# A fused GNN layer on eight cores: square root for the LayerNorm on ScalarE, the message bias on VectorE, gate weights fetched after the filter weights

## The chip, the cores and the metric

One Trainium2 chip, all eight NeuronCores, each with its own four of the 32 batches and no talk between them. The metric is device time in microseconds (us) of the slowest core. PE is TensorE's matmuls, DVE is VectorE, ACT is ScalarE, POOL is GpSimd, SP the engine that issues most of the DMAs.

## The reference

```python
h = relu(layernorm(x))                     # x: 32 x 256 nodes x 128 channels, float32
c = relu(bn1(conv1(h)))                    # 1-tap, 128 -> 128
x_conv = relu(bn2(conv2(c)) + h)           # 17 taps along the nodes
s = h @ w_se.T + b_se                      # 3 numbers per node
A = exp(-|s_n - s_m|^2) * adj              # 256 x 256 per batch
msg = relu(h @ w_msg.T + b_msg)
x_nmp = A @ msg
gi = concat([x_conv, x_nmp]) @ w_ih.T + b_ih;  gh = h @ w_hh.T + b_hh
r, z = sigmoid(gi_r + gh_r), sigmoid(gi_z + gh_z)
out = x + (1 - z) * tanh(gi_n + r * gh_n) + z * h
```

LayerNorm needs, per node, the mean and 1/sqrt(variance + 1e-5).

## The kernel before, in words

A core holds 1024 tokens as eight tiles of 128 tokens by 128 channels (`xt`), in two halves of four. Everything fits in on-chip memory, and each engine's program is one straight list written by hand; engines meet at semaphores, so an engine does its list in order and whatever stands behind a waiting instruction waits too.

The head: `x_tok` lands in four groups. DVE takes statistics (L355), joins them to mean and variance (L361, `mom_done`), adds the epsilon (L365), and POOL raises it to the power -1/2 (L216, `rstd`). Five of the eight tiles are normalised by DVE (`norm_apply`, L369), three by ACT (`centre`, `scaled`). PE transposes four tiles into a bank (L611), ACT evacuates them with Relu as `h` (`h_evac`, L244), and PE runs conv1 (L616), the messages (L626) and the three-number product (L635). Ahead of that, 17 matmuls on a tile of ones (`warm`, L602) keep PE busy while the data is on its way.

The message bias: the accumulation of `messages` is opened by `message_bias` (L619), a matmul of ones with two rows that hold the bias split in two parts, which DVE prepares from a 1 KB transfer (L442 to L447). ACT evacuates with Relu (L261).

The middle: the 17-tap filter over four interleaved phases of the nodes. Operands that go through the fast float32r format are split in a high part (ACT copies) and a low part (DVE subtracts: `low`, L382), and each product is three matmuls (`split_group`, L592). The first filter groups run in plain float32 (L597) on sums of taps that DVE makes (`tap_sum`, L385) and on `dif0` (L474). After it: `distances` (L653), Exp on ACT (`affinity`, L253), product with the mask on DVE (L389), the second filter, `aggregate` (L597), and on DVE `own_sum`, `pair_sum` (L528, L535) and `content_lo` (L541), which give the content input `xc` of the gates.

The gates: reset, candidate and update products of 128x512 or 128x256 (L592), each from three sources, hidden (`HID`), content (`CON`, waits `xcl_done`) and aggregate (`AGG`, waits `agl_done`). Then Tanh on ACT and four pieces of the last elementwise work on DVE (L412, L418), each sent out by SP.

SP's list of DMAs: two groups of x, `first` (small weights and vectors), `w2` (filter weights), `wg` (gate weights), then behind `s_w2` the mask and the residual. A table load of ACT is not in the source; the build puts one ahead of the first activation, at the place in ACT's list where that stands.

## Time and profile before

| | |
|---|---|
| median of 2 runs | 52.99 us (52.95 to 53.03) |
| the profiled execution | 52.97 us |
| its span, slowest core (core 7) | 50.9 us |
| spans of cores 0 to 7 | 50.4, 50.3, 50.9, 50.8, 50.4, 50.5, 50.5, 50.9 us |
| mean granted clock of the cores | 0.992, 0.998, 0.981, 1.000, 0.998, 1.000, 0.996, 1.000 |
| busy in the span: PE, DVE, ACT, POOL | 45.2 (89%), 40.5 (80%), 25.1 (49%), 4.7 us (9%) |

The span is the time from the first to the last instruction of a core; 2.07 us of the profiled execution lie outside it. Times in rows are counted from the start of the span. Busy times of PE contain overlap of pipelined matmuls, so the starts of rows, not their lengths, tell PE's pace.

### The profile page before, as it was taken

To read this page: it belongs to the slowest core of one execution; us is meant where nothing else is said; L and a number is where in the kernel's file an instruction comes from. 1 tells how busy PE (TensorE), PEld (TensorE's weight loads), DVE (VectorE), ACT (ScalarE), POOL (GpSimd) and SP (SyncE) were. 2 spreads that over 40 slices of the span, in tenths; PEclk is the share of its full clock that TensorE was granted. 3 is DMA by queue.
4 is the path that set the end of the run, shared out by engine and by line. 5 is a ranking of instruction groups with operands and counts; after the bars stand their busy time and mean duration, and the time that the engine had idled before them with its cause. 6 is when DMAs were issued, how large, how long until landed. Compare 5 with 4: busy or idle time off the path is not lost.

```text
span 50.9 us, 802 instructions; the slowest of 8 cores (50.3 to 50.9 us)
## 1 busy us (share of the span) xinstructions
PE 45.2 (89%) x282; PEld 39.2 (77%) x282; DVE 40.5 (80%) x100; ACT 25.1 (49%) x45; POOL 4.7 (9%) x14
## 2 busy tenths in 40 slices
PE   1999967999999999999999999999999999999000
PEld 1999854592888888899987999988887878998000
DVE  3207999989999999999999799999592494899810
ACT  0270566265999994899101940435405505753300
POOL 4400477900000000000000000000000000000000
PEclk9999999999999999999999999999999999999975
DMA  0397978866899500000000000000000000001441
GB/s 0 91 338 120 151 246 319 314 260 114 303 393 341 126 23 0 0 0 0 0 0 0 0 0 0 13 0 0 0 0 0 0 0 0 0 0 64 142 155 52
DMA packets 1879, 4.53 MB, mean 89 GB/s; under 512 B 210, under 2 KB 1364, under 8 KB 1620
## 3 DMA queue, kind: packets, MB, share of 16 engines
q1 hardware_dynamic: 1584, 4.23, 27.2%
q10 hardware_dynamic: 292, 0.26, 1.6%
q8 instruction: 2, 0.03, 0.3%
q14 instruction: 1, 0.01, 0.0%
HBM read 3.97 MB, written 0.52 MB: 88 GB/s over the span
## 4 chain that ended last, share of the span: by engine, by line
PE 76%; DVE 10%; DMA 7%; ACT 1%; issue 1%; DVEq 0%
PE bank L592 44%; PE bank L597 19%; DMA xt<-x_tok 7%; PE bank L626 4%; PE bank L616 3%; DVE stats L355 3%; PE bank L653 2%; DVE moments L361 2%; PE bank L619 1%; PE bank L635 1%; DVE xt L369 1%; ACT tz L284 1%; PE bank L611 1%; DVE cand L412 1%; DVE final L418 1%
## 5 line engine op out<-in xcount | busy, mean ns | idle before, releaser
L602 PE MATMUL bank<-ones 128*128 128x128 f32 x34 | 6.0, 350 | 1.5 <-DVE ones L420 1.0
L602 PEld LDWEIGHTS bank<-ones 128*128 128x128 f32 x34 | 5.6, 260 | 1.7 <-DVE ones L420 1.0
L592 PE MATMUL bank<-xa_hi,wa_hi 128*128 128x256 f32 x14 | 4.0, 285 | 0.0
L592 PE MATMUL bank<-xa_lo,wa_hi 128*128 128x256 f32 x14 | 4.0, 285 | 0.0
L592 PE MATMUL bank<-xa_hi,wa_lo 128*128 128x256 f32 x14 | 4.0, 284 | 0.0
L597 PE MATMUL bank<-dif,w_sum 128*128 128x256 f32 x16 | 3.8, 379 | 0.0
L253 ACT ACTIVATE bank<-bank 128x512 f32<-128x512 f32 x4 | 2.1, 590 | 3.4 <-PE bank L653 3.4
L597 PE MATMUL bank<-mask,msg 128*128 128x256 f32 x16 | 3.6, 379 | 0.0
L355 DVE BATCH_NORM_STATS2 stats<-xt 128x6 f32<-128x128 f32 x8 | 1.7, 281 | 2.3 <-DMA xt<-x_tok 2.3
L592 PE MATMUL bank<-xb_hi,wb_hi 128*128 128x256 f32 x12 | 3.5, 294 | 0.0
L592 PE MATMUL bank<-xb_hi,wb_lo 128*128 128x256 f32 x12 | 3.4, 286 | 0.0
L592 PE MATMUL bank<-xb_lo,wb_hi 128*128 128x256 f32 x12 | 3.4, 285 | 0.0
L597 PEld LDWEIGHTS bank<-dif,w_sum 128*128 128x128 f32 x16 | 2.9, 189 | 0.4
L597 PEld LDWEIGHTS bank<-mask,msg 128*128 128x128 f32 x16 | 3.0, 190 | 0.4
L592 PE MATMUL bank<-h_hi,wg_hi 128*128 128x512 f32 (+1 forms) x8 | 3.1, 386 | 0.0
L257 ACT ACTIVATE xc_hi<-xc 128x512 fp32r<-128x512 f32 x2 | 1.3, 632 | 3.5 <-DVE xc L535 3.5
L274 ACT ACTIVATE tr<-bank,bias_c 128x512 f32<-128x512 f32 x2 | 1.4, 688 | 2.9 <-PE bank L592 2.9
L395 DVE SCALAR_TENSOR_TENSOR tr<-tr,ghn 128x512 f32<-128x512 f32 x2 | 1.4, 692 | 1.7 <-ACT tr L274 1.7
L389 DVE TENSOR_TENSOR mask<-bank,mask 128x512 f32<-128x512 f32 x4 | 2.5, 683 | 0.3 <-ACT bank L253 0.3
L592 PE MATMUL bank<-h_lo,wg_hi 128*128 128x512 f32 (+1 forms) x8 | 2.7, 340 | 0.0
L592 PE MATMUL bank<-xc_hi,wg_lo 128*128 128x512 f32 (+1 forms) x8 | 2.7, 340 | 0.0
L592 PE MATMUL bank<-agg_hi,wg_lo 128*128 128x512 f32 (+1 forms) x8 | 2.7, 339 | 0.0
(127 smaller groups left out, 126.4 us busy)
## 6 DMA issues: line engine op xcount, KB each, us to landing
w_raw<-w SPq DMA_DIRECT2D x1, 1088.0 KB, 9.1
mask<-mask_t SPq DMA_DIRECT2D x1, 1024.0 KB, 5.8
wg_raw<-wg SPq DMA_DIRECT2D x1, 576.0 KB, 10.0
...
```

Source lines behind the costliest of these rows:

```text
L253: act.activation(bank[B_DIST[b]][:], bank[B_DIST[b]][:], ACT.Exp).then_inc(exp_done, 1)
L257: act.activation(xc_hi[:, halves(2 - c)], xc[:, halves(2 - c)], ACT.Relu).then_inc(xch_done, 1)
L274: act.activation(tr[:, halves(1 - c)], bank[B_R[c]][:], ACT.Tanh, bias=bias_c[:, 2:3], scale=0.5)\
L355: last = dve.bn_stats(stats[:, t], xt[:, t])
L361: last = dve.bn_aggr(moments[:, t], stats[:, t])
L389: dve.tensor_tensor(mask[:, b], bank[B_DIST[b]][:], mask[:, b], ALU.mult).then_inc(aff_done, 1)
L395: dve.scalar_tensor_tensor(tr[:, at], tr[:, at], 1.0, ghn[:, at], ALU.add, ALU.mult).then_inc(rg_done, 1)
L592: last = pe.matmul(out_, w, x, start=first and q == 0, stop=last_ and q == len(pairs) - 1)
L597: last = pe.matmul(out_, w, x, start=q == 0, stop=q == len(terms) - 1)
L602: pe.matmul(bank[B_WARM][:, 0:P], ones[:], ones[:], start=True, stop=True)
L616: pe.matmul(bank[B_CONV1[k]][:], w1_sb, h[:, halves(k)], start=True, stop=True).then_inc(c1_mm, 1)
L626: last = pe.matmul(o[:, i], h[:, j * HALF + b * P:j * HALF + (b + 1) * P], wm_sb, start=False, stop=i == HALF_TILES - 1)
```

## The change

- LayerNorm: ACT takes Sqrt of the variance with the epsilon as its bias (`deviation`), DVE takes the reciprocal (`norm_scale`). POOL's two power operations and DVE's two additions go. DVE normalises tiles 0, 1, 2 before it looks at the last group of x; ACT keeps one tile of each half (3 and 7).
- The message bias goes from PE to DVE: a full 128x128 tile of bias rows is fetched, the messages are evacuated without Relu (ACT, Copy), DVE adds the bias to each half (L552) after `p_sum`, ACT applies Relu (L332), and `aggregate` waits for that (`relu_done`). The preparation of the two bias rows goes.
- Transfers: `wg` is issued behind `s_w2`, the bias tile after it, mask and residual behind `s_wg`. The hidden part of the gate weights is split later, on ACT after `xa_hi`, on DVE after `xa_lo`.
- Order on DVE: the constants of the batch norms (`scale_c`, `bias_c`) behind `h_hi_part(0)` and `h_lo_part(0)`; `h_lo_part(1)` and `dif0` ahead of the tap sums; the second `base_sum` behind the affinities.
- Order on PE: 13 warm-up matmuls at the start become 9 and four later ones become four in other places; the hidden products of both resets and of the first two update pieces come before the aggregate ones.

ACT's list at the LayerNorm of the first tiles, before (`[waits ...]` names the semaphores on which the instruction waits):

```order
L231 DMA xt<-x_tok 128x256 x2
L233 DMA brow<-bias_rows 2x128 [waits brow_zero]
L236 ACT_TABLE_LOAD
L236 ACTIVATE xt<-xt,minus_mean 128x128 [waits mean_done]
L236 ACTIVATE xt<-xt,minus_mean 128x128
L240 ACTIVATE xt<-xt,rstd 128x128 [waits ctr_done,rstd_done]
L240 ACTIVATE xt<-xt,rstd 128x128 [waits ctr_done]
```

and now:

```order
L225 DMA xt<-x_tok 128x256 x2
L229 ACT_TABLE_LOAD [waits mom_done]
L229 ACTIVATE std<-moments,eps 128x4 [waits eps_set]
L233 ACTIVATE xt<-xt,minus_mean 128x128 [waits mean_done]
L237 ACTIVATE xt<-xt,rstd 128x128 [waits ctr_done,rstd_done]
L241 ACTIVATE h<-bank 128x512 [waits tr_done]
L229 ACTIVATE std<-moments,eps 128x4 [waits mom_done]
```

The table load stood behind the DMA issues and waited for nothing; it now stands behind the wait for the first moments, and the Sqrt of the second half stands behind the evacuation of the first.

ACT's list ahead of the exponentials, before (`bank` of L253 is the distances of a batch):

```order
L333 ACTIVATE xb_hi<-pair_cd 128x544 [waits pcd_done]
L335 ACTIVATE wb_hi<-w_sum 128x512 [waits s13_done]
L336 ACTIVATE wg_hi<-wg_raw 128x768
L253 ACTIVATE bank<-bank 128x512 [waits di_mm] x4
L257 ACTIVATE xc_hi<-xc 128x512 [waits xc_done] x2
```

and now:

```order
L328 ACTIVATE wb_hi<-w_sum 128x512 [waits s13_done]
L329 ACTIVATE wg_hi<-wg_raw 128x768
L332 ACTIVATE msg<-msg 128x512 [waits mb_done] x2
L250 ACT_TABLE_LOAD
L250 ACTIVATE bank<-bank 128x512 [waits di_mm] x4
L254 ACTIVATE xc_hi<-xc 128x512 [waits xc_done] x2
```

Two Relus that wait for DVE's bias additions and a second table load now stand ahead of the exponentials.

PE's list in the gates, before (banks 4 and 5 are the two halves of the reset gate, 3 and 1 the first two pieces of the update gate):

```order
L592 MATMUL bank4<-xc_hi,wg_hi 128x512 [waits xcl_done,wg_lo_done]
L592 MATMUL bank4<-xc_lo,wg_hi 128x512
L592 MATMUL bank4<-xc_hi,wg_lo 128x512
L592 MATMUL bank5<-h_hi,wg_hi 128x512
L592 MATMUL bank5<-h_lo,wg_hi 128x512
L592 MATMUL bank5<-h_hi,wg_lo 128x512
L592 MATMUL bank4<-agg_hi,wg_hi 128x512 [waits agl_done]
```

and now:

```order
L588 MATMUL bank5<-xc_hi,wg_hi 128x512 [waits xcl_done]
L588 MATMUL bank5<-xc_lo,wg_hi 128x512
L588 MATMUL bank5<-xc_hi,wg_lo 128x512
L588 MATMUL bank3<-h_hi,wg_hi 128x256
L588 MATMUL bank3<-h_lo,wg_hi 128x256
L588 MATMUL bank3<-h_hi,wg_lo 128x256
L588 MATMUL bank1<-h_hi,wg_hi 128x256
L588 MATMUL bank1<-h_lo,wg_hi 128x256
L588 MATMUL bank1<-h_hi,wg_lo 128x256
L588 MATMUL bank4<-agg_hi,wg_hi 128x512 [waits agl_done]
```

Both hidden reset products (six matmuls) now stand ahead of the first content product, and the six update matmuls, which stood behind the candidate products, stand ahead of the aggregate products.

The diff, cut to its core:

```diff
@@ -30,7 +30,7 @@
-WARM_UP, WARM_STATS, WARM_VAR, WARM_RSTD = 13, 1, 1, 2
+WARM_UP, WARM_STATS, WARM_MOMENTS, WARM_H = 9, 1, 2, 1
...
@@ -187,8 +184,10 @@
                 sp.dma_start(xt[:, at], x_tok[g]).then_inc(s_x[g], 16)
             sp.dma_start(first_sb[:], first).then_inc(s_first, 16)
             sp.dma_start(w2_raw[:], w2).then_inc(s_w2, 16)
+            sp.wait_ge(s_w2, 16)
             sp.dma_start(wg_raw[:], wg).then_inc(s_wg, 16)
-            sp.wait_ge(s_w2, 16)
+            sp.dma_start(bias_m[:], bias_rows).then_inc(s_row, 16)
+            sp.wait_ge(s_wg, 16)
             sp.dma_start(mask[:], mask_t).then_inc(s_mask, 16)
             sp.dma_start(res[:], x_chan).then_inc(s_res, 16)
             for q, at in enumerate(PIECES):
...
@@ -208,14 +207,9 @@
-            minus_half1 = minus_half[:].unsqueeze(2)
             pool.wait_ge(half_set, 1)
-            for k in range(2):
-                at = half_tiles(k)
-                pool.wait_ge(var_done, k + 1)
-                pool.tensor_tensor(rstd[:, at], var_eps[:, at], minus_half1[:, at], ALU.pow).then_inc(rstd_done, 1)
             pool.wait_ge(affine_chain, 1)
-            pool.tensor_tensor(scale_c[:], tmp_c[:], minus_half[:, 0:2], ALU.pow).then_inc(scale_pow, 1)
+            pool.tensor_tensor(scale_c[:], tmp_c[:], minus_half[:], ALU.pow).then_inc(scale_pow, 1)
...
@@ -229,8 +223,11 @@
-            act.wait_ge(brow_zero, 1)
-            act.dma_start(brow[0:2], bias_rows).then_inc(s_row, 16)
+
+            def deviation(k):
+                act.wait_ge(mom_done, k + 1)
+                act.activation(std[:, half_tiles(k)], moments[:, half_tiles(k), 1:2], ACT.Sqrt, bias=eps[:])\
+                    .then_inc(std_done, 1)
...
@@ -258,7 +255,7 @@
-                act.activation(msg[:, half_tiles(q)], message_lot(q), ACT.Relu).then_inc(ms_act, 1)
+                act.activation(msg[:, half_tiles(q)], message_lot(q), ACT.Copy).then_inc(ms_act, 1)
...
@@ -284,18 +281,14 @@
-            act.wait_ge(mean_done, 1)
-            centre(2)
-            centre(3)
-            act.wait_ge(rstd_done, 1)
-            scaled(2, 1)
-            scaled(3, 2)
-            act.wait_ge(mean_done, 2)
-            centre(7)
-            h_evac(0)
-            act.wait_ge(rstd_done, 2)
-            scaled(7, 3)
-            h_evac(1)
+            act.wait_ge(eps_set, 1)
+            for k in range(2):
+                deviation(k)
+                act.wait_ge(mean_done, k + 1)
+                centre(HALF_TILES * k + 3)
+                act.wait_ge(rstd_done, k + 1)
+                scaled(HALF_TILES * k + 3, k + 1)
+                h_evac(k)
...
@@ -304,8 +297,6 @@
             messages_evac(0)
-            act.wait_ge(s_wg, 16)
-            act.activation(wg_hi[:, HID], wg_raw[:, HID], ACT.Copy).then_inc(wg_hi_done, 1)
...
@@ -317,6 +308,8 @@
             act.activation(flat(xa_hi[:, 1:3]), flat(pair_ab[:]), ACT.Copy).then_inc(xa_hi_done, 1)
+            act.wait_ge(s_wg, 16)
+            act.activation(wg_hi[:, HID], wg_raw[:, HID], ACT.Copy).then_inc(wg_hi_done, 1)
             act.wait_ge(s_w2, 16)
...
@@ -334,6 +327,9 @@
             act.activation(wg_hi[:, CON:AGG + 1], wg_raw[:, CON:AGG + 1], ACT.Copy).then_inc(wg_hi_done, 1)
+            for q in range(2):
+                act.wait_ge(mb_done, q + 1)
+                act.activation(msg[:, half_tiles(q)], msg[:, half_tiles(q)], ACT.Relu).then_inc(relu_done, 1)
             for b in range(CORE_B):
...
@@ -362,8 +358,12 @@
                 at = half_tiles(k)
-                dve.tensor_scalar(var_eps[:, at], moments[:, at, 1:2], EPS, None, ALU.add).then_inc(var_done, 1)
                 dve.tensor_scalar(minus_mean[:, at], moments[:, at, 0:1], -1.0, None, ALU.mult).then_inc(mean_done, 1)
+
+            def norm_scale(k):
+                dve.wait_ge(std_done, k + 1)
+                dve.reciprocal(rstd[:, half_tiles(k)], std[:, half_tiles(k)]).then_inc(rstd_done, 1)
+                dve.wait_ge(rstd_done, k + 1)
...
@@ -426,32 +426,25 @@
-            dve.wait_ge(ones_set, 1)
-            dve.tensor_copy(ones_r[:], ones[:]).then_inc(ones_r_set, 1)
 
             norm_stats(0)
             norm_stats(1)
             norm_moments(0)
             norm_stats(2)
+            norm_scale(0)
+            for t in (0, 1, 2):
+                norm_apply(t)
             norm_stats(3)
             norm_moments(1)
-            dve.wait_ge(rstd_done, 1)
-            norm_apply(0)
-            norm_apply(1)
-            dve.wait_ge(s_row, 16)
-            dve.tensor_copy(brow_hi[:], brow[:]).then_inc(brow_hi_done, 1)
-            dve.wait_ge(brow_hi_done, 1)
-            dve.tensor_scalar(brow_low_row[:], brow_hi[:].bitcast(f32), ident[:, 1:2], None, ALU.mult)\
-                .then_inc(brow_low_done, 1)
-            dve.wait_ge(brow_low_done, 1)
-            dve.tensor_tensor(brow_parts[:], brow[:], brow_low_row[:], ALU.subtract).then_inc(bias_set, 1)
             dve.wait_ge(s_first, 16)
             dve.tensor_scalar(tmp_c[:], vcol[:, V_V1:V_V2 + 1:4], EPS, None, ALU.add).then_inc(affine_chain, 1)
             dve.tensor_tensor(bias_c[:, 2:4], vcol[:, V_IR:V_IZ + 1], vcol[:, V_HR:V_HZ + 1], ALU.add)\
                 .then_inc(affine_chain, 1)
-            dve.wait_ge(rstd_done, 2)
+            norm_scale(1)
             for t in (4, 5, 6):
                 norm_apply(t)
+            h_hi_part(0)
+            h_lo_part(0)
             dve.wait_ge(scale_pow, 1)
             dve.tensor_tensor(scale_c[:], scale_c[:], vcol[:, V_G1:V_G2 + 1:4], ALU.mult).then_inc(affine_chain, 1)
             dve.tensor_copy(bias_c[:, 4:5], vcol[:, V_IN:V_IN + 1])
...
@@ -462,16 +455,15 @@
 
-            h_hi_part(0)
-            h_lo_part(0)
             h_hi_part(1)
+            h_lo_part(1)
+            dve.wait_ge(pad_set, 1)
+            dve.wait_ge(c1_act, 1)
+            dve.tensor_tensor(dif0[:], shifted(c1[:, 0], UC), twice(c1[:, 1, :, 0:UC]), ALU.subtract).then_inc(d0_done, 1)
 
             dve.wait_ge(s_w2, 16)
             tap_sum(S01, 0, 1, s01_done)
             tap_sum(S23, 2, 3, s23_done)
...
@@ -481,15 +473,14 @@
-            h_lo_part(1)
-            dve.wait_ge(wg_hi_done, 1)
-            low(wg_lo[:, HID], wg_raw[:, HID], wg_hi[:, HID]).then_inc(wg_lo_done, 1)
             dve.wait_ge(xa_hi_done, 1)
             low(xa_lo[:, 0], dif_ab[:, 1, :, 0:UC], xa_hi[:, 0]).then_inc(xa_lo_done, 1)
             dve.wait_ge(wa_hi_done, 1)
             low(wa_lo[:, 0:4], w2_sum[:, S02], wa_hi[:, 0:4]).then_inc(wa_lo_done, 1)
             dve.wait_ge(xa_hi_done, 2)
             low(flat(xa_lo[:, 1:3]), flat(pair_ab[:]), flat(xa_hi[:, 1:3])).then_inc(xa_lo_done, 1)
+            dve.wait_ge(wg_hi_done, 1)
+            low(wg_lo[:, HID], wg_raw[:, HID], wg_hi[:, HID]).then_inc(wg_lo_done, 1)
             dve.wait_ge(wa_hi_done, 2)
             low(wa_lo[:, 4:NW1], w2_raw[:, 0:TAPS:2], wa_hi[:, 4:NW1]).then_inc(wa_lo_done, 1)
 
...
@@ -555,13 +546,18 @@
+            dve.wait_ge(s_row, 16)
+            for q in range(2):
+                dve.wait_ge(ms_act, q + 1)
+                dve.tensor_tensor(msg[:, half_tiles(q)], msg[:, half_tiles(q)],
+                                  bias_m[:].unsqueeze(1).to_broadcast([P, HALF_TILES, P]), ALU.add).then_inc(mb_done, 1)
             dve.wait_ge(wg_hi_done, 2)
             low(wg_lo[:, CON:AGG + 1], wg_raw[:, CON:AGG + 1], wg_hi[:, CON:AGG + 1]).then_inc(wg_lo_done, 1)
             base_sum(1)
-            base_sum(2)
             dve.wait_ge(s_mask, 16)
             for b in range(CORE_B):
                 affinity(b)
+            base_sum(2)
...
@@ -656,6 +648,7 @@
             def aggregate(b):
+                pe.wait_ge(relu_done, b // 2 + 1)
                 pe.wait_ge(aff_done, b + 1)
...
@@ -673,19 +666,14 @@
             warm(WARM_STATS)
-            pe.wait_ge(var_done, 1)
-            warm(WARM_VAR)
-            pe.wait_ge(rstd_done, 1)
-            warm(WARM_RSTD)
+            pe.wait_ge(mom_done, 1)
+            warm(WARM_MOMENTS)
             pe.wait_ge(ident_set, 1)
-            transpose_x(0, 2)
-            pe.wait_ge(ones_r_set, 1)
-            pe.wait_ge(bias_set, 1)
-            for q in range(2):
-                message_bias(q)
+            transpose_x(0)
+            warm(WARM_H)
             pe.wait_ge(s_first, 16)
             conv1(0)
-            transpose_x(1, 1)
+            transpose_x(1)
             for q in range(2):
                 messages(q, 0)
             conv1(1)
...
@@ -746,21 +734,23 @@
 
-            reset_part(0, HID, hid, first=True)
+            for c in range(2):
+                reset_part(c, HID, hid, first=True)
             pe.wait_ge(wg_lo_done, 2)
-            pe.wait_ge(xcl_done, 1)
-            reset_part(0, CON, con)
-            reset_part(1, HID, hid, first=True)
+            for c in range(2):
+                pe.wait_ge(xcl_done, c + 1)
+                reset_part(c, CON, con)
+            for q in (0, 1):
+                update_part(q, HID, hid, first=True)
             pe.wait_ge(agl_done, 2)
-            reset_part(0, AGG, agg, last_=True).then_inc(r_mm, 1)
-            pe.wait_ge(xcl_done, 2)
-            reset_part(1, CON, con)
-            reset_part(1, AGG, agg, last_=True).then_inc(r_mm, 1)
+            for c in range(2):
+                reset_part(c, AGG, agg, last_=True).then_inc(r_mm, 1)
             for c in range(2):
                 cand_part(c, CON, con, first=True)
                 cand_part(c, AGG, agg, last_=True).then_inc(in_mm, 1)
             for q in range(len(PIECES)):
-                update_part(q, HID, hid, first=True)
+                if q > 1:
+                    update_part(q, HID, hid, first=True)
                 update_part(q, CON, con)
                 update_part(q, AGG, agg, last_=True).then_inc(z_mm, 1)
 
...
@@ -797,7 +787,7 @@
-        "bias_rows": np.broadcast_to(a["b_msg"], (2, P)),
+        "bias_rows": np.broadcast_to(a["b_msg"], (P, P)),
```

## Rows read from the trace of the kernel before

**Rows 1.** The page: the chain that ended last, its share by engine.

```profile
PE 76%; DVE 10%; DMA 7%; ACT 1%; issue 1%; DVEq 0%
```

**Rows 2.** Timeline of the matmuls, 0 to 15 us: start, us, engine, line, operation.

```profile
1.04 6.91 PE L602 MATMUL bank<-ones 128*128 128x128 f32 x34 [1.04 <-DVE ones L420]
...
14.00 1.25 PE L597 MATMUL bank<-dif,w_sum 128*128 128x256 f32 x5
```

**Rows 3.** Timeline of all engines, 0 to 14 us.

```profile
2.26 1.28 ACT L236 ACT_TABLE_LOAD   x1 [2.26 <-issue]
...
4.67 0.38 DVE L361 BATCH_NORM_AGGREGATE moments<-stats 128x2 f32<-128x6 f32 x4
...
5.41 1.03 POOL L216 TENSOR_TENSOR rstd<-var_eps,minus_half 128x4 f32<-128x4 f32 x1 [3.28 <-DVE var_eps L365]
...
7.07 0.39 ACT L236 ACTIVATE xt<-xt,minus_mean 128x128 f32<-128x128 f32 x1
...
8.13 0.85 DVE L369 TENSOR_SCALAR xt<-xt,moments,rstd 128x128 f32<-128x128 f32 x3
...
8.42 0.60 ACT L244 ACTIVATE h<-bank 128x512 f32<-128x512 f32 x1 [0.96 <-PE bank L611]
...
9.06 0.16 DVE L456 TENSOR_TENSOR scale_c<-scale_c,first_sb 128x2 f32<-128x2 f32 x1
...
9.53 0.18 DVE L463 TENSOR_TENSOR bias_c<-first_sb,tmp_c 128x2 f32<-128x2 f32 x1
...
10.73 0.60 ACT L244 ACTIVATE h<-bank 128x512 f32<-128x512 f32 x1 [1.43 <-PE bank L611]
...
11.36 0.43 DVE L374 CAST h_hi<-h 128x512 fp32r<-128x512 f32 x1 [0.58 <-ACT h L244]
...
11.71 1.29 DVE L385 TENSOR_TENSOR w_sum<-w_raw 128x512 f32<-128x512 f32 x2
...
12.91 0.72 DVE L474 TENSOR_TENSOR dif<-c 128x544 f32<-128x544 f32 x1
```

**Rows 4.** Timeline of VectorE, 14 to 30 us.

```profile
18.70 1.35 DVE L382 TENSOR_TENSOR wa_lo<-w_raw,wa_hi 128x1152 fp32r<-128x1152 f32 x1
...
25.43 0.75 DVE L556 SCALAR_TENSOR_TENSOR p_sum<-bank,scale_c,p_own 128x512 f32<-128x512 f32 x1
26.09 0.95 DVE L382 TENSOR_TENSOR wg_lo<-wg_raw,wg_hi 128x768 fp32r<-128x768 f32 x1
26.96 1.29 DVE L521 TENSOR_TENSOR base<-p_sum,h 128x512 f32<-128x512 f32 x2
```

**Rows 5.** Timeline of all engines, 14 to 36 us.

```profile
27.87 2.05 ACT L253 ACTIVATE bank<-bank 128x512 f32<-128x512 f32 x4 [3.36 <-PE bank L653]
...
28.55 2.48 DVE L389 TENSOR_TENSOR mask<-bank,mask 128x512 f32<-128x512 f32 x4 [0.30 <-ACT bank L253]
...
30.95 0.74 DVE L528 SCALAR_TENSOR_TENSOR base<-bank,scale_c,base 128x512 f32<-128x512 f32 x1
...
33.98 1.48 DVE L541 SCALAR_TENSOR_TENSOR xc_lo<-xc,xc_hi 128x512 fp32r<-128x512 f32 x2
```

**Rows 6.** Timeline of the gates' matmuls and of the end, 35 to 49 us.

```profile
35.57 0.59 PE L592 MATMUL bank<-h_hi,wg_hi 128*128 128x512 f32 x1
...
42.51 0.40 PE L592 MATMUL bank<-agg_hi,wg_lo 128*128 128x512 f32 x1
...
44.49 0.69 DVE L406 TENSOR_TENSOR cand<-cand,h 128x512 f32<-128x512 f32 x1 [0.19 <-ACT cand L279]
...
48.24 0.43 DVE L418 SCALAR_TENSOR_TENSOR final<-cand,res 128x256 f32<-128x256 f32 x1
```

**Rows 7.** Core 2, timeline of VectorE, 4 to 6 us.

```profile
5.02 0.38 DVE L361 BATCH_NORM_AGGREGATE moments<-stats 128x2 f32<-128x6 f32 x4
```

**Rows 8.** DMA issues by tile: KB, us from issue to landing.

```profile
w_raw<-w SPq DMA_DIRECT2D x1, 1088.0 KB, 8.5
wg_raw<-wg SPq DMA_DIRECT2D x1, 576.0 KB, 9.8
```

More of the change, by code:

```diff
@@ L79, in gnn_layer @@
         stats, moments = sb("stats", [P, TILES, 6]), sb("moments", [P, TILES, 2])
-        var_eps, rstd = sb("var_eps", [P, TILES, 1]), sb("rstd", [P, TILES, 1])
+        std, rstd, eps = sb("std", [P, TILES, 1]), sb("rstd", [P, TILES, 1]), sb("eps", [P, 1])
         minus_mean = sb("minus_mean", [P, TILES, 1])
@@ L420, in _ @@
             dve.memset(ones[:], 1.0).then_inc(ones_set, 1)
[L421 removed]
+            dve.memset(eps[:], EPS).then_inc(eps_set, 1)
             dve.memset(c1[:, :, :, 0:PAD], 0.0)
@@ L471, in _ @@
             tap_sum(S23, 2, 3, s23_done)
-            dve.wait_ge(pad_set, 1)
-            dve.wait_ge(c1_act, 1)
-            dve.tensor_tensor(dif0[:], shifted(c1[:, 0], UC), twice(c1[:, 1, :, 0:UC]), ALU.subtract).then_inc(d0_done, 1)
             dve.wait_ge(s01_done, 1)
@@ L616, in conv1 @@
                 pe.matmul(bank[B_CONV1[k]][:], w1_sb, h[:, halves(k)], start=True, stop=True).then_inc(c1_mm, 1)
-            def message_bias(q):
-                pe.matmul(message_lot(q), ones_r[:], brow_parts[:].unsqueeze(1).to_broadcast([P, HALF_TILES, P]),
-                          start=True, stop=False)
             def messages(q, j):
@@ L625, in messages @@
                     b = (HALF_TILES * q + i) // MT
-                    last = pe.matmul(o[:, i], h[:, j * HALF + b * P:j * HALF + (b + 1) * P], wm_sb, start=False,
-                                     stop=i == HALF_TILES - 1)
+                    last = pe.matmul(o[:, i], h[:, j * HALF + b * P:j * HALF + (b + 1) * P], wm_sb, start=True,
+                                     stop=True)
                 if j == MT - 1:
```

27 lines of the change are left out of this document (12 added, 15 removed).

## The prediction

> **What bounds the kernel now.** I read the chain that ended last first: it is PE for 76% of the span, DVE for 10% and ACT for 1% [rows 1]. The reader is to see that PE, once it has `h`, has no hole: the first filter group starts at 14.00 [rows 2] and the gates at 35.57 [rows 6], and the matmuls between follow one another. Then I looked at the two ends of the chain in the timeline.
>
> The head. On core 7 the moments of the first half are done at 4.67 + 0.38 = 5.05. POOL's power ends at 5.41 + 1.03 = 6.44, and ACT evacuates `h` at 8.42 and 10.73 [rows 3]. What `h` waits for at 8.42 is not the power alone: the warm-up matmuls (34 records in 6.91 us, 0.20 each) last until 7.95 and the transposes stand behind them [rows 2]. Core 2 has its moments only at 5.40 [rows 7], 0.35 later, and has the same span of 50.9; so a late landing of x costs little in this head, because PE's own list is as late.
>
> The end. The 30th gate matmul, the last candidate one, starts at 42.51 and ends at 42.91. Two steps later DVE starts `cand - h` at 44.49 and then works until 48.24 + 0.43 = 48.67 on eight pieces of about 0.43 [rows 6], that is, without a hole. So the end is 48.67 - 42.91 = 5.76 us behind the last candidate matmul, and it is DVE's; PE's update products run beside it.
>
> **The change, part by part**, in times of core 7.
>
> *Head, first half.* The order shows the table load behind the wait for the moments. Before, it took 1.28 us at 2.26, where ACT had nothing to do [rows 3]; now it starts at 5.10 and ends at 6.38. Sqrt on 128x4: a 128x128 activation takes 0.39, a 128x512 one 0.60 [rows 3]; their slope leaves about 0.3 for 4 elements, so 6.70. No reciprocal stands in the trace; the small DVE operations are 0.16 and 0.18 [rows 3], so it is at least about 0.15, and even 0.4 would add only 0.2. `rstd` is there at 6.9 (before 6.44: what the power gave up, the load takes back with 0.45 more). Three normalisations take 0.85 [rows 3], to 7.75; the last transposes and `h_evac(0)` follow at about 8.3 to 8.9, level with 8.42 to 9.02. The bias matmuls that go from PE, and the three preparations that go from DVE, lay in front of nothing that was late, so I book them at 0; the message bias on PE stood in the time in which PE waited for `h`.
>
> *Head, second half.* Its Sqrt stands behind `h_evac(0)`: 8.9 to 9.2, reciprocal to 9.4, tiles 4 to 6 to 10.25. They started at 8.13 before [rows 3] and start at 9.4 now. Transposes and `h_evac(1)`: 10.75, as before (10.73), when PE was still in conv1. DVE is another matter: `h_hi(0)` and `h_lo(0)` take it to 11.35 and the six constants of the batch norms (9.06 to 9.53 + 0.18, so 0.65 [rows 3]) to 12.0. Now `h_hi(1)`, `h_lo(1)`, `dif0` and the first tap sum must come ahead of the first filter matmul: 0.35 for `h_hi(1)` (11.36 to 11.71), 0.65 for `h_lo(1)`, 0.65 for `dif0` and 0.68 for the sum (half of 1.29, in full length) [rows 3], together 2.35. PE starts the filter at 14.45 instead of 14.00: **+0.45**.
>
> *Transfers.* `w2` was on its way for 8.5 us [rows 8], issued ahead of `wg` in the same queue, so it lands as before, near 10.6. `wg` is issued then instead of at 2.6 and took 9.8 us behind the larger one [rows 8]; alone, with about half the bytes of `w2`, it should be in by 16 at the latest, and ACT asks for it at about 18. The mask comes behind it, near 21, and DVE needs it at 31. The bias tile has until 27. Cost 0; the cover of `wg` is some 2 us, and without it each us of lateness stands in front of the splits of the filter operands.
>
> *DVE in the middle.* It has no hole from 11.36 to the end of `base_sum`, 26.96 + 1.29 [rows 3, 4], so it keeps the 0.65 by which it is late at 12.0. To this comes a wait of about 0.4: `wa_hi` on ACT now stands behind the gate weights' copy, and `wa_lo` (18.70 before [rows 4]) waits for it. `p_sum` goes from 25.43 to 26.55. Then the new part: two additions of 128x512 float32. The nearest row is `cand - h`, 0.69 [rows 6], so 0.65 a piece when they follow one another: 28.5. ACT's second Relu on the messages: 28.55 to 29.15. Then the second table load, 1.28: 30.45. Exponentials start there, against 27.87 before. DVE's first mask product came 0.68 behind the first exponential [rows 5]: 31.13 instead of 28.55. DVE had taken the gate weights (0.95) and the first `base_sum` in the meantime and idles about 1.1 us. Products 2.4 (28.55 to 30.95), the moved `base_sum` 0.62, then `own_sum` to `content_lo` 33.98 - 30.95 = 3.03 [rows 5], and half of 1.48 for the first `content_lo`: it ends at 37.95 and PE can use it at 38.0.
>
> *PE at the gates.* Without a stall PE starts the gates at 35.57 + 0.45 = 36.0. A 512-wide matmul takes (42.51 - 35.57)/29 = 0.24 [rows 6], so the two hidden reset products keep it busy until 37.45. Then it waits 0.55 for `content_lo`. From 38.0 on: 24 matmuls of 512 up to the end of the candidates, 5.65, and the six of 256 that moved ahead of them, 0.12 each, 0.7; with 0.17 for the last to drain, 44.5. Before it was 42.91: **+1.6**, made of 0.45 (head), 0.55 (stall) and 0.6 to 0.7 (update products now ahead of the candidates). The aggregate parts are ready at 39.9, when PE gets to them at 40.1, so part of those 0.7 us fills what would have been a wait. What PE saves behind the candidates gains nothing, since DVE's 5.76 us set the end.
>
> **The sum.** 48.67 + 1.6 = 50.25 on core 7, 54.6 us for the execution (52.97 + 1.6). The new head has no slack behind the moments, so a core whose x lands late passes it on: core 2 with 0.35 [rows 7] gives 54.9. The profiled execution and the median of the runs differ by 0.02, so this is also the predicted median: **54.9 us**, 3.6% slower. The bounds of this case: without any stall at the gates 54.3 with the late core, with 0.4 more in DVE's chain 55.6.
>
> A rule bears on the table load. The row of before shows 1.28 us for the load alone [rows 3]. The Trainium skill, page "ScalarE: Activation LUTs", section "What ACT_TABLE_LOAD costs", puts a drain of about 1.38 us beside a load of 1.28, 2.66 us for each switch of sets; by that the sum would be 1.38 + 1.38 larger, about 57.7.
>
> **The rivals.**
>
> *The loads cost more than their row.* A load's row ends at 2.26 + 1.28 = 3.54 and the next activation depends on moments of 5.05 [rows 3], so up to 1.5 us behind a load would not be seen in this trace. Now both loads have a waiting activation behind them, and both are on DVE's chain. At the bound `content_lo` comes 3.0 us later and the time is 57.9; halfway 56.4. For it: nothing in the trace excludes it. Against: no row shows it. 15%. (The skill's page would put it at 57.7, near the bound.)
>
> *Not slower: the first load runs where it ran before.* If the load does not wait for the moments, `rstd` is there at 5.8 (DVE is in the statistics until 5.65), and both halves and DVE's chain come about 1.1 us earlier; PE starts the filter near 13.4. The stall at the gates stays, as DVE's additions and the second load are there still. Then core 7 ends at 49.2, and the time is 53.5 to 53.9; if the second load is covered too, 53.3. The point from which it decides: the load's start before 3.8, so that it ends before the moments do. For it: the build, not the source, sets the place, and before it was early. Against: the order of the new kernel shows it behind the wait. With cases in which DVE's chain is simply shorter than I add up, 24%.
>
> *PE's head at a lower pace.* The warm-ups end near 6.2 now, 1 us ahead of the first transpose, and the first matmuls run at 0.20 a record [rows 2]. If transposes and conv1 run at half pace, `h` of the second half is 0.9 later; most of that falls into the stall at the gates. 55.2 to 56.3, 7%.
>
> *Faster.* Both loads covered, no stall, and DVE's last 5.76 us shorter because the update gates are ready early: the last is against the row, as DVE has no hole there. Under 51.9 us, 5%.
>
> **How the numbers follow.** My forecast has 49%: 54.2 to 55.7. From 53.2 to 57.0 lie the forecast, most of the second rival, the slow pace and the nearer half of the costly loads, together about 8 in 10. A difference under 2% (1.06 us, about what measurement of this kernel can tell from no change) is up to 54.05: 0.24 with the second rival. Faster by over 2%: 0.05. Slower: 0.71.
>
> **What would show it.** Right, if ACT's table load starts just behind the first moments (near 5.1) and a second one lies between the Relus on the messages and the exponentials; if `rstd` is later than 6.44 by some 0.4; if the first filter matmul starts at about 14.4 and has waited for DVE; if the first mask product is near 31 with a hole of 1 us before it on DVE; if PE waits at the first content product; and if DVE has no hole in its last 4 us. Wrong, if the load lies at 2.3, if Sqrt starts long after a load's end, if PE has holes at the aggregate products instead, or if the gate weights are late and hold up ACT's splits near 18.

## The result: 3.5% slower, and the profile after

The changed kernel takes 55.08 us (median of 11 executions, 54.27 to 56.04), the kernel before 53.0 in the same sessions. The ratio is 1.0345, 95% interval [1.0304, 1.0386]. The profiled execution took 55.05 us with a span of 53.2 on core 3, the slowest; the other cores have 52.0 to 52.6. Medians here count every execution, ratios leave out those in which the cores of one die fell behind; where the two differ, read the ratio.

Two things have to be told apart. Six of the eight cores look alike (spans 52.0 to 52.3, before 50.3 to 50.9). Cores 1 and 3 have one event more, a fall of TensorE's granted clock.

The head on core 3, timeline (start, us, engine, line, operation, idle before and what ended it):

```profile
4.53 0.38 DVE L357 BATCH_NORM_AGGREGATE moments<-stats 128x2 f32<-128x6 f32 x4
...
4.99 1.28 ACT L229 ACT_TABLE_LOAD   x1 [4.99 <-DVE moments L357]
...
6.29 0.30 ACT L229 ACTIVATE std<-moments,eps 128x4 f32<-128x4 f32 x1
...
6.62 0.18 DVE L365 RECIPROCAL rstd<-std 128x4 f32<-128x4 f32 x1 [1.11 <-ACT std L229]
...
7.32 0.86 PE L607 MATMUL bank<-ident,xt 128*128 128x128 f32 x4 [1.31 <-DVE xt L369]
...
8.22 0.60 ACT L241 ACTIVATE h<-bank 128x512 f32<-128x512 f32 x1 [0.85 <-PE bank L607]
...
8.96 2.04 PE L612 MATMUL bank<-h,first_sb 128*128 128x512 f32 x2 [0.55 <-ACT h L241]
...
9.25 0.86 DVE L369 TENSOR_SCALAR xt<-xt,moments,rstd 128x128 f32<-128x128 f32 x3
...
11.90 0.60 ACT L241 ACTIVATE h<-bank 128x512 f32<-128x512 f32 x1 [2.11 <-PE bank L607]
...
14.23 1.28 DVE L385 TENSOR_TENSOR w_sum<-w_raw 128x512 f32<-128x512 f32 x2
...
15.31 1.90 PE L593 MATMUL bank<-dif,w_sum 128*128 128x256 f32 x8
```

The load no longer stands at 2.26 [rows 3]; it starts when the moments are done and DVE waits 1.11 us for `std`. Sqrt starts 0.02 us after the load's end. PE has a hole of 1.31 us ahead of the transposes, where before it had none [rows 2]. Then conv1's two matmuls take 2.04 us. The page's row of the granted TensorE clock, each digit a slice of 1.33 us, shows why:

```profile
PEclk9999997559999999999999999999999999999999
```

From about 9 to 12 us the clock is at half, the lower of its two levels (1.2 instead of 2.4 GHz). The same work on core 0, whose clock did not fall:

```profile
4.47 0.38 DVE L357 BATCH_NORM_AGGREGATE moments<-stats 128x2 f32<-128x6 f32 x4
...
7.26 0.86 PE L607 MATMUL bank<-ident,xt 128*128 128x128 f32 x4 [0.74 <-DVE xt L369]
...
8.90 1.10 PE L612 MATMUL bank<-h,first_sb 128*128 128x512 f32 x2 [0.56 <-ACT h L241]
...
14.03 2.00 PE L593 MATMUL bank<-dif,w_sum 128*128 128x256 f32 x8
```

From the end of the moments to the first filter matmul it is 9.18 us on core 0 and 10.40 on core 3. Before it was 8.48 to 8.95 on the eight cores (8.95 on core 7 [rows 2, 3]).

The middle on core 0:

```profile
26.25 0.74 DVE L547 SCALAR_TENSOR_TENSOR p_sum<-bank,scale_c,p_own 128x512 f32<-128x512 f32 x1
...
26.91 1.28 DVE L552 TENSOR_TENSOR msg<-msg,bias_m 128x512 f32<-128x512 f32 x2
27.62 1.24 ACT L332 ACTIVATE msg<-msg 128x512 f32<-128x512 f32 x2 [2.86 <-DVE msg L552]
...
28.88 1.28 ACT L250 ACT_TABLE_LOAD   x1
...
28.98 0.68 DVE L512 TENSOR_TENSOR base<-p_sum,h 128x512 f32<-128x512 f32 x1
...
30.17 2.05 ACT L250 ACTIVATE bank<-bank 128x512 f32<-128x512 f32 x4
...
30.86 2.48 DVE L389 TENSOR_TENSOR mask<-bank,mask 128x512 f32<-128x512 f32 x4 [1.20 <-ACT bank L250]
...
35.68 0.58 PE L588 MATMUL bank<-h_hi,wg_hi 128*128 128x512 f32 x1
...
36.89 1.47 DVE L532 SCALAR_TENSOR_TENSOR xc_lo<-xc,xc_hi 128x512 fp32r<-128x512 f32 x2
...
37.72 0.47 PE L588 MATMUL bank<-xc_hi,wg_hi 128*128 128x512 f32 x1 [0.29 <-DVE xc_lo L532]
```

The additions take 0.64 each; the second load starts 1.26 us after the first Relu on `msg` and is exposed whole; DVE waits 1.20 for the first exponential. PE's first content product starts 2.04 us after the gates' first matmul, behind six matmuls; the row shows 0.29 of idle for `xc_lo`. The end of the same core, first DVE, then PE:

```profile
44.94 0.69 DVE L406 TENSOR_TENSOR cand<-cand,h 128x512 f32<-128x512 f32 x1
...
49.54 0.43 DVE L418 SCALAR_TENSOR_TENSOR final<-cand,res 128x256 f32<-128x256 f32 x1
```

```profile
43.84 0.39 PE L588 MATMUL bank<-agg_hi,wg_lo 128*128 128x512 f32 x1
```

The 30th large matmul, the last candidate one, starts at 43.84, and the last `final` ends at 49.97, 6.13 us later; before it was 48.67 - 42.51 = 6.16 [rows 6]. The tail of DVE is what it was. Of the transfers, from the page (KB, us from issue to landing), `w2` is 0.3 faster and `wg` takes 4.5 instead of 9.8 [rows 8]; no row waits for either:

```profile
w_raw<-w SPq DMA_DIRECT2D x1, 1088.0 KB, 8.2
...
wg_raw<-wg SPq DMA_DIRECT2D x1, 576.0 KB, 4.5
```

For comparing kernels I cut each core's span at four points of the timeline: end of the first moments, first filter matmul, first gate matmul, end of the last `final`, end of the span. In us, of the profiled execution, from cores whose clock did not fall in the head:

| kernel | head | filter and aggregate | gates to last `final` | tail | median | ratio [95%] |
|---|---|---|---|---|---|---|
| before | 8.48 to 8.95 | 21.56 | 13.10 | 2.3 to 2.4 | 53.0 | 1 |
| after | 9.18 (10.4, 10.5 on two cores) | 21.64 | 14.29 | 2.3 to 2.4 | 55.08 | 1.0345 [1.0304, 1.0386] |
| e7 transfer alone | 8.48 to 8.78 (9.56 on core 6) | 21.56 to 21.63 | 13.10 | 2.3 to 2.6 | 53.07 | 0.9964 [0.9927, 1.0001] |
| e8 gate order alone | 8.46 to 9.40 | 21.56 to 21.64 | 13.79 | 2.3 to 2.7 | 53.84 | 1.0105 [1.0067, 1.0144] |
| e1 first load early | 7.96 to 8.49 | 21.66 | 14.27 | 2.3 to 2.8 | 53.5 | 1.0106 [1.0072, 1.0139] |
| e2 more warm-ups | 9.17 (9.35, 9.54 on two cores) | 21.65 | 14.27 | 2.3 to 2.6 | 54.43 | 1.027 [1.0231, 1.031] |
| e3 base sum back | 9.17 to 9.30 (four cores 10.0 to 11.5) | 21.65 | 13.67 | 2.3 to 2.4 | 56.1 | 1.0308 [1.0234, 1.0382] |
| e4 second load early | 9.17 (five cores 10.1 to 10.5) | 21.65 | 13.69 | 2.5 to 3.0 | 55.34 | none |
| e5 = e1+e3+e4 | 7.95 to 8.09 | 21.65 | 13.69 | 2.5 to 3.0 | 53.51 | 0.9998 [0.9952, 1.0044] |
| e6 = e5, gate order back | 7.95 to 9.41 | 21.65 | 12.97 | 2.9 to 3.9 | 53.33 | 1.0009 [0.9967, 1.005] |
| e9 = e6 without early Exp, more warm-ups | 7.96 to 9.21 | 21.64 | 13.50 | 2.3 to 2.5 | 53.21 | 1.0046 [1.0012, 1.0079] |
| e10 = e6, more warm-ups | 7.96 to 9.25 | 21.64 | 12.97 | 3.0 to 3.6 | 53.55 | 1.0081 [1.0048, 1.0114] |
| e11 gate order back | 9.18 (five cores 10.5) | 21.65 | 14.09 | 2.3 to 2.8 | 55.02 | 1.03 [1.024, 1.036] |
| e12 = e9 with a Copy more | 8.3 to 9.35 | 21.65 | 13.48 | 3.3 to 3.6 | 53.99 | 1.017 [1.0134, 1.0206] |

### The profile page after: what moved, and what is told of

It is laid out like the page before. It is cut to its first block, busy times and chain, and to the rows that moved or that the text cites. A ratio compares the mean times of both kernels' runs of the same rounds, so it can differ in the third digit from the quotient of the medians.

```text
span 53.2 us, 787 instructions; the slowest of 8 cores (52.0 to 53.2 us)
## 1 busy us (share of the span) xinstructions
PE 45.8 (86%) x272; PEld 39.1 (73%) x272; DVE 41.5 (78%) x99; ACT 27.4 (52%) x48; POOL 3.5 (7%) x12
## 4 chain that ended last, share of the span: by engine, by line
PE 74%; DVE 7%; DMA 5%; ACT 5%; issue 3%; DVEq 0%; ACTq 0%
PE bank L588 40%; PE bank L593 18%; PE bank L612 5%; DMA xt<-x_tok 5%; PE bank L618 4%; PE bank L607 3%; DVE cand L412 2%; ACT L229 2%; PE bank L645 2%; DVE stats L351 2%; ACT h L241 1%; PE bank L627 1%; DVE final L418 1%; ACT tz L281 1%; DVE moments L357 1%
## 5 line engine op out<-in xcount | busy, mean ns | idle before, releaser
L598 PE MATMUL bank<-ones 128*128 128x128 f32 x26 | 5.4, 389 | 1.0 <-DVE ones L420 1.0
L598 PEld LDWEIGHTS bank<-ones 128*128 128x128 f32 x26 | 5.1, 300 | 1.0 <-DVE ones L420 1.0
L612 PE MATMUL bank<-h,first_sb 128*128 128x512 f32 x4 | 3.1, 858 | 0.6 <-ACT h L241 0.6
L607 PEld LDWEIGHTS bank<-ident,xt 128*128 128x128 f32 x8 | 1.4, 184 | 2.8 <-issue 1.5
L607 PE MATMUL bank<-ident,xt 128*128 128x128 f32 x8 | 1.9, 363 | 1.3 <-DVE xt L369 1.3
L588 PE MATMUL bank<-xc_hi,wg_hi 128*128 128x512 f32 (+1 forms) x8 | 2.8, 348 | 0.1
L241 ACT ACTIVATE h<-bank 128x512 f32<-128x512 f32 x2 | 1.2, 597 | 3.0 <-PE bank L607 3.0
```

The source lines that it names most:

```text
L241: act.activation(h[:, halves(k)], bank[B_TRANS[k]][:], ACT.Relu).then_inc(h_done, 1)
L588: last = pe.matmul(out_, w, x, start=first and q == 0, stop=last_ and q == len(pairs) - 1)
L598: pe.matmul(bank[B_WARM][:, 0:P], ones[:], ones[:], start=True, stop=True)
L607: last = pe.transpose(bank[B_TRANS[k]][:, q * P:(q + 1) * P], xt[:, t], ident[:])
L612: pe.matmul(bank[B_CONV1[k]][:], w1_sb, h[:, halves(k)], start=True, stop=True).then_inc(c1_mm, 1)
```

## The experiments

### Parts of the change on the kernel before: e7, e8

e7 holds only the gate weights' transfer back and splits their hidden part later.

```diff
-sp.dma_start(wg_raw[:], wg).then_inc(s_wg, 16)
 sp.wait_ge(s_w2, 16)
+sp.dma_start(wg_raw[:], wg).then_inc(s_wg, 16)
+sp.wait_ge(s_wg, 16)
...
```

> The kernel before with the transfers of the change alone: the gate weights' transfer behind s_w2, mask and residual behind s_wg, and the hidden part of the gate weights split later on ACT and DVE. Theory (all of it has cover): 53.0, the same. Rival (the copy of the gate weights in front of wa_hi holds up the filter's operands): 53.3 to 53.6. Rival (the filter weights land earlier when nothing runs beside them and the tap sums with them): 52.7.

53.07 us, ratio 0.9964: this part of the change costs nothing, as booked. The one long head (9.56 on core 6, at a granted clock of 1.00) comes from the warm-ups, as told at e9 below. e8 moves only PE's gate products; of its edit, the update products:

```diff
...
+for q in (0, 1):
+    update_part(q, HID, hid, first=True)
 pe.wait_ge(agl_done, 2)
...
```

> The kernel before with PE's order of the change in the gates alone (both hidden reset products first, both content ones, the hidden products of the first two update pieces, then the aggregate ones). Theory (the end hangs on the last candidate product and DVE behind it): 0.7 slower, 53.6 to 53.8. Rival (the end hangs on the last update product): same, 53.0. Rival (it fills a wait): faster, 52.7.

Gates to last `final` went from 13.10 to 13.79 on every core, 53.84 us: 0.69 us, six matmuls of 256 columns ahead of the candidates.

### The first table load: e1, e2

e1 adds an activation of one column ahead of the wait for the moments, so that the build puts the load there.

```diff
 act.wait_ge(eps_set, 1)
+act.activation(early[:, 0:1], eps[:], ACT.Sqrt)
```

> The changed kernel with one activation more: a Sqrt of one column of the epsilon tile into a tile nobody reads, ahead of the wait for the first moments on ACT, so that the first table load runs at about 2.3 us. Theory (the load behind the moments is on the path): rstd, both halves of h and the first filter matmul come 1.0 to 1.2 us earlier, and the 0.7 us hole of PE ahead of the transposes closes, so no core shows a lower granted clock there; spans of undisturbed cores 52.3 -> 51.2, time 53.2 to 53.8. Rival (the load costs nothing there because DVE has other work): within 0.3 us of 55.1. Rival (the clock alone): 54.3.

53.5 us. ACT on core 0 of e1:

```profile
1.64 1.28 ACT L286 ACT_TABLE_LOAD   x1 [1.64 <-PEq L798]
2.94 0.20 ACT L286 ACTIVATE early<-eps 128x1 f32<-128x1 f32 x1
5.25 0.30 ACT L230 ACTIVATE std<-moments,eps 128x4 f32<-128x4 f32 x1 [2.11 <-DVE moments L359]
```

With the load at 1.64 the head is up to 1.2 us shorter, and no core's clock fell. One instruction of 0.20 us brings 1.6 us by the medians and 1.3 by the ratios, since it removes both the exposed load and, on most cores, the hole that goes with it. e2 leaves the load where it is and only fills PE's hole.

```diff
-WARM_UP, WARM_STATS, WARM_MOMENTS, WARM_H = 9, 1, 2, 1
+WARM_UP, WARM_STATS, WARM_MOMENTS, WARM_H = 9, 1, 5, 1
```

> The changed kernel with five warm-up matmuls instead of two behind the first moments, which fills PE's hole ahead of the first transposes. Theory (the hole lets the granted clock fall on some core in most executions, and that core sets the time): no granted clock below 0.98 in the first 12 us, all spans near 52.3, time 54.3 to 54.5. Rival (the clock falls for another reason): 55.1, with cores at 0.97 as before. Rival (the warm-ups hold up the transposes): spans of all cores 0.2 to 0.4 longer.

54.43 us, with the head still at 9.17 on six of eight cores. On the other two (9.35 and 9.54) the warm-ups do hold up the transposes, without making them the slowest. So the fallen clock costs an execution 0.65 us by the medians; by the ratios it is 0.4, and their intervals just touch. In the profiles of the four kernels that keep the late load and two warm-ups (after, e3, e4, e11) conv1's first two matmuls took 1.5 to 2.05 us on 16 of 32 cores, always behind a hole ahead of the transposes (0.90 to 1.65 us). In the other ten kernels none of 80 did. Over all executions, for which only each core's mean granted clock is on record, it is less clean. With the early load and two warm-ups some core is at 0.968 or less in none of the 6 executions of e1, but in one of 12 of e5 and four of 12 of e6 (the longest took 57.49 us); with five warm-ups (e2, e9, e10, e12) in none of 36. And holes alike, as 1.65 on core 4 of after and 1.35 on core 0 of e6, were not followed by it, so the hole goes before and is not by itself enough; what decides between two cores stays open.

### PE's wait at the gates: e3, e4, e11, e5

```diff
...
 base_sum(1)                       # e3: DVE
+base_sum(2)
 dve.wait_ge(s_mask, 16)
```

> The changed kernel with the second base_sum of DVE back ahead of the affinities, where DVE waits 1.2 us for the exponentials. Theory (PE's 0.3 us wait at the first content product is the only thing that DVE's lateness costs): content_lo 0.6 earlier, the wait of PE gone, 0.3 us faster than the changed kernel: 54.8. Rival (DVE's chain sets the end in full): 0.6 faster, 54.5. Rival (nothing): 55.1.

```diff
+act.activation(early[:, 1:2], eps[:], ACT.Exp)     # e4: ACT, ahead of the Relus on msg
 for q in range(2):
```

> The changed kernel with an Exp of one column ahead of the two Relus on the messages, so that the second table load runs near 25 us, where ACT waits for DVE. Theory: exponentials start 1.28 earlier, the first mask product 1.2 earlier, PE's wait at the gates (0.3) gone: 54.8, as with the moved base_sum. Rival (the lateness of the exponentials costs in full): 53.9. Rival (a load that waits for nothing is no cheaper): 55.1.

Each alone took 0.6 us from gates to last `final` (14.29 to 13.67 and 13.69), twice what I had read from the 0.29 of idle in PE's row; the whole wait is gone with either. The ends of matmuls are modelled, so the idle before a matmul is too short: starts tell it. From the first gate matmul to the first content product is 2.04 in after and 1.57 in e5 (34.35 to 35.92), a wait of 0.47; from there to the first aggregate product it is 2.21 and 2.09, which is the rest of the 0.6. The medians, though, stayed at 55.3 and above: in the two profiles the clock fell on four and five cores, and the slowest core, one of them, hid a gain that all undisturbed ones have. Two of the six executions of e3 took 59.6 and 60.0 us; nothing on record explains them. e11 puts only the gate order back.

```diff
-for q in (0, 1):
-    update_part(q, HID, hid, first=True)
 pe.wait_ge(agl_done, 2)
...
-    if q > 1:
-        update_part(q, HID, hid, first=True)
+    update_part(q, HID, hid, first=True)
```

> The kernel after the change with one edit: the update products of the hidden part back behind the candidate products. Theory (they stand on the path that sets the end, six of 256 columns each for two pieces, as the kernel before with this order alone was 0.7 longer from gates to end): gates to last `final` 13.6 on undisturbed cores instead of 14.29, and 54.3 to 54.5 us instead of 55.08. Rival (in this kernel they only fill a wait that is there anyway, for the aggregate's low parts, which come late because DVE's chain is late): a wait of up to 0.7 appears at the first aggregate product, gates to end stays at 14.2 and the time at 55.0.

The rival held: 14.09 instead of 14.29, 55.02 us. PE on core 4 of e11:

```profile
36.92 0.40 PE L588 MATMUL bank<-h_hi,wg_lo 128*128 128x512 f32 x1
37.62 0.47 PE L588 MATMUL bank<-xc_hi,wg_hi 128*128 128x512 f32 x1 [0.30 <-DVE xc_lo L532]
...
38.88 0.40 PE L588 MATMUL bank<-xc_hi,wg_lo 128*128 128x512 f32 x1
39.52 0.50 PE L588 MATMUL bank<-agg_hi,wg_hi 128*128 128x512 f32 x1 [0.24 <-DVE agg_lo L537]
...
43.50 0.39 PE L588 MATMUL bank<-agg_hi,wg_lo 128*128 128x512 f32 x1
```

Two waits: 0.47 at the content (2.04 from 35.58), and now one at the aggregate, where 0.64 lie between starts that are otherwise 0.23 apart: 0.41. The update products had filled the second. So the costs do not add: 13.0 without either, 0.7 for the products alone (e8, and e5 against e6), 1.1 for DVE's lateness alone (e11), 1.3 for both. e5 takes e1, e3 and e4 together.

> The changed kernel with three edits at once: the Sqrt of one column ahead of the wait for the moments, the Exp of one column ahead of the Relus on the messages, and the second base_sum back ahead of the affinities. Theory (PE's wait at the first content product, about 0.5 us, is all that the late exponentials cost): 0.5 faster than the kernel with the early Sqrt alone (53.5), so 53.0. Rival (DVE's chain is the bound of the whole and gives back 1.2 + 0.6): 51.7 to 52.0. Rival (the wait moves to the aggregate products): 53.4.

Head 7.95 to 8.09, gates 13.69, ratio 0.9998: the gates are still 0.6 longer than before, and the head is 0.5 to 0.9 shorter. Against e1 it is level by the medians (53.51 and 53.5) and 0.6 faster by the ratios, which is what the gates gave.

### Better than both? e6, e9, e10

e6 is e5 with the gate order of e11.

> The same three edits, and the hidden products of the first two update pieces back behind the candidate products, where they stood before the change. Theory (DVE's last 5.8 us hang on the last candidate product, so six matmuls of 0.12 us ahead of it cost 0.7): 0.7 faster than with the three edits alone, about 52.3, under the kernel before. Rival (the end hangs on the last update product, PE's last): no gain, 53.0. Rival (PE would then wait for the aggregate parts): 0.2 to 0.4.

It went down to 12.97, as expected, and the time did not move (1.0009, against 0.9998 of e5). With 13.10 before, this also answers for the message bias, which was never put back alone: on DVE it costs the gates nothing once the load and the base sum are out of its way. Two things ate the gain, both new. First, the head is 7.95 on core 2 and 9.37 on core 0. Core 0 of e6:

```profile
4.19 0.38 DVE L360 BATCH_NORM_AGGREGATE moments<-stats 128x2 f32<-128x6 f32 x4
...
4.61 0.30 ACT L230 ACTIVATE std<-moments,eps 128x4 f32<-128x4 f32 x1 [1.46 <-DVE moments L360]
...
6.08 0.49 DVE L354 BATCH_NORM_STATS2 stats<-xt 128x6 f32<-128x128 f32 x2 [1.31 <-DMA xt<-x_tok]
6.49 0.16 DVE L368 RECIPROCAL rstd<-std 128x4 f32<-128x4 f32 x1
...
6.68 0.86 DVE L372 TENSOR_SCALAR xt<-xt,moments,rstd 128x128 f32<-128x128 f32 x3
...
7.18 0.86 PE L610 MATMUL bank<-ident,xt 128*128 128x128 f32 x4 [1.35 <-DVE xt L372]
```

`std` is there at 4.91, but DVE takes the reciprocal at 6.49: ahead of it in DVE's list stand the statistics of the third group of x, and they wait 1.31 us for their DMA. In after such a wait lies under the table load. On core 2 the group is there by 5.06, and the reciprocal starts at 5.46. Second, the tail, 2.9 to 3.9 us. For it, e9 leaves the early Exp out and e10 keeps it; both have five warm-ups (the line of e2).

> The kernel after the change with four edits: a one-column Sqrt ahead of the wait for the moments (early first table load), five instead of two warm-up matmuls behind the moments, base_sum(2) back ahead of the exponentials, and the update products of the hidden part back behind the candidates. The second table load stays where it is. The kernel with the first, third and fourth of these plus an early second load had heads of 7.95 to 9.41 us from the moments to the first filter matmul and a tail of 2.9 to 3.9 us behind the last `final`, which ate its gain. Theory A (those two are accidents of the clock and of the output's landing): head 8.0 on all cores, gates to last `final` 13.0 to 13.3, tail 2.3, so a span of 50.6 to 50.9 and 52.5 to 53.0 us, level with the kernel before or 0.3 below. Theory B (the early Exp load is what lengthens the tail): the same here, 52.5 to 53.0, but the sister kernel with the early Exp shows the tail of 2.9 to 3.9 again. Theory C (gates that come early lengthen the tail in any kernel): tail of 2.9 or more here too, and 53.3 us.

> As the sister kernel, plus the early second table load (a one-column Exp ahead of the Relus on the messages). Theory A (accidents): head 8.0 on all cores, gates to last `final` 12.9 to 13.0, tail 2.3: 52.3 to 52.7 us, faster than the kernel before by 0.3 to 0.7. Theory B (early Exp lengthens the tail): tail 2.9 to 3.9, 53.2 us, slower than the sister kernel by 0.3 or more. Theory C (early gates lengthen the tail in any kernel): both 53.3.

Theory B is right on the tail (2.3 to 2.5 in e9, 3.0 to 3.6 in e10). e9 has 0.5 us more at the gates (its second load is exposed, and no update products fill the wait at the aggregate) and is nevertheless not the slower of the two: 0.3 us less by the medians, 0.2 by ratios whose intervals overlap. Neither reaches the 52.5 that I expected at best. The head was not steadied: 7.96 on core 2 of e9, 9.21 on core 1. Here it is the warm-ups themselves. PE on core 1 of e9, by stretches of 1 us (length, PE busy and the number of its matmuls that lie at least in part in the stretch, granted clock, DMA share, GB/s), and on core 2:

```profile
5.00:6.00 1.00, 1.00 (x7) 1.00 0.58 172
6.00:7.00 1.00, 1.00 (x7) 1.00 0.85 317
7.00:8.00 1.00, 1.00 (x10) 1.00 0.95 366
```

```profile
4.00:5.00 1.00, 1.00 (x9) 1.00 0.83 112
5.00:6.00 1.00, 1.00 (x10) 1.00 0.71 162
```

The counts hold matmuls that reach in from the stretch before; by their starts the same matmuls come at 5 a us (0.20 apart) and later at 9 (0.11 apart), with 1.00 in the row of the clock both times. On core 2 the pace rises near 4 us and the last warm-up ends at 6.17, on core 1 only near 7, and it ends at 7.48: PE's list, which the transposes stand behind, is then later than the data. The same step stands behind the 9.56 of e7's core 6, where it comes at 7.3. A factor of nearly two is also what lies between conv1's matmuls at the two levels of the clock (2.04 and 1.10), so the clock may be what steps here; the row does not show it, and whether it misses a change so early, or why the step comes at other times on other cores, stays open. So three more warm-ups help a kernel whose data comes late (e2) and cost one whose data comes early: e10 is e6 with them, and takes 0.2 us more by the medians, 0.4 by the ratios.

### The tail: e12

```diff
-act.activation(early[:, 1:2], eps[:], ACT.Exp)     # e10
+act.activation(early[:, 1:2], eps[:], ACT.Copy)
```

> The kernel with the early first load, five warm-ups, base_sum(2) and the update products put back, and at the place of the one-column Exp a one-column Copy, which needs no table of its own: so the second table load stays behind the Relus and ScalarE's list has as many activations as in the kernel with the early Exp. The four kernels with the early Exp are the only ones whose row of the instruction queue q14 has two packets (0.02 MB) instead of one (0.01), and the only ones in which the output pieces take a median of 2.2 to 2.5 us to land instead of 1.9 and the span ends up to 3.9 us behind the last `final` instead of 2.3. Theory A (one activation more in that place lengthens ScalarE's list past a point at which one more piece of instructions is fetched, late, beside the outputs): two packets, 2.9 to 3.5 us behind the last `final`, spans of 51.7 to 52.3 and 53.6 to 54.0 us. Theory B (it is the load or the Exp itself at that place): one packet, 2.3 us, gates to last `final` 13.5 as in the kernel without it, and 53.1 to 53.3 us.

Theory A holds: the second load is back at 28.67, gates to last `final` is 13.48 as in e9, and the tail is 3.3 to 3.6. 53.99 us against 53.21 of e9: one Copy of one column, 0.18 us on an idle ACT, costs 0.8 by the medians and 0.7 by the ratios. On core 0 of e9, the row of q14, a queue of the kind "instruction", over the whole span (packets, MB, share of 16 engines), and the last two output pieces (KB, us from issue to landing):

```profile
q14 instruction: 1, 0.01, 0.0%
...
out<-final SPq DMA_DIRECT2D x2, 128.0 KB, 1.9
```

and on core 0 of e12:

```profile
q14 instruction: 2, 0.02, 0.2%
...
out<-final SPq DMA_DIRECT2D x2, 128.0 KB, 3.1
```

q14 has a second packet in e4, e5, e6, e10 and e12 and in no other kernel. The same row of core 0 of e12 for 49.0 to 49.5 us alone, just behind the last `final` (48.95), shows where it lies:

```profile
q14 instruction: 1, 0.01, 19.4%
```

19.4% of 16 engines in 0.5 us are 1.55 us for this one packet; the stretch before, 48.0 to 49.0, has no row of q14, and neither has core 0 of e9 from 46.0 to its end. So the packet runs beside the last two output pieces, which land 3.1 us after their issue instead of 1.9. By the packets' own times the span ends 1.69 to 1.70 us after this packet on each of the 24 cores of e6, e10 and e12, whose tails range from 2.9 to 3.9: the end follows the packet. In e4 and e5 the packet starts 0.2 to 0.4 us ahead of the end of `final`, and the tails are 2.4 to 3.1. What the packet carries, and by what it holds up the pieces, no run shows.

## Why the prediction was right, and where it was not

54.9 was predicted, 55.08 measured. Step by step, against core 7 of before:

- **First load.** Predicted at 5.10 behind the moments, 1.28 us; found at 4.99 on core 3 and 1.28. Sqrt 0.30 as estimated from two shapes, the reciprocal 0.18. `rstd` 1.89 us after the moments' end (6.80 less 4.91), predicted 1.85 (6.9 less 5.05).
- **Head.** From moments to filter I had 14.45 - 5.05 = 9.40; undisturbed cores show 9.17 to 9.18. DVE's order was right (two splits, `dif0`, first tap sum ahead of PE, whose weight load on core 0 waits 0.20 us for that sum), and the term was 0.2 too large.
- **Transfers.** Right, cost 0 (e7). `wg` landed at 14.8, where I allowed 16.
- **DVE in the middle.** From the filter's start to `p_sum` 12.22 (predicted 26.55 - 14.45 = 12.10), to the first mask product 16.83 (predicted 16.68), idle 1.20 (1.1).
- **Gates.** Start to the end of `final` 14.29; predicted 50.25 - 36.0 = 14.25. The wait of 0.55 measured 0.47 at the content product, and 0.6 in all (e3, e4). That the update products fill part of a wait is e11's second wait; the sum with both was right.
- **The late core, +0.35. This step failed.** I expected the slowest core to be one whose x landed late. That the head passes lateness on is right (9.17 or 9.18 on six cores, with moments from 4.56 to 4.93), but no core was late: the moments of core 3 ended at 4.91, earlier than core 7's 5.05 before. What made it the slowest is the fallen clock, 1.22 us in the head (10.40 against 9.18), of which 0.23 came back at the gates (14.06 against 14.29); on core 1 it is 1.33 and 0.53. The prediction had this event among its rivals, hole of 1 us and all, priced it at 55.2 to 56.3 and gave it 7%; but one of eight cores is enough, and in 11 of the 12 executions with a list of cores of the changed kernel some core has a mean granted clock of 0.968 or less (lowest before, in the profiled execution: 0.981). It is worth 0.4 to 0.65 us (e2), the term in its place 0.35, and the head was 0.2 shorter than booked; the two errors largely cancel, so it is in part luck that 54.9 lies so near 55.08. The one execution without it, no core under 0.985, took 54.27; my sum without a late core was 54.6, and the head's 0.2 comes off that.
- **Rival, costlier loads.** Refuted at both switches: 0.02 us from the load's end to Sqrt (4.99 + 1.28 = 6.27, Sqrt at 6.29) and 0.01 to the Exp (28.88 + 1.28 = 30.16, Exp at 30.17); nor is there a pause ahead of the second load, which starts 0.02 after the Relus' end at 28.86. The Trainium skill, page "ScalarE: Activation LUTs", section "What ACT_TABLE_LOAD costs", adds a drain of about 1.38 us to each load, by which an estimate of the time would have been 57.7. This trace does not agree.
- **Rival, early first load.** Did not happen, but e1 made it so: 53.5 us, where I had 53.5 to 53.9.
